# One group's search for the largest gates ahead of the last stage, three groups' inside its first 36 steps

### What is the reference?

```python
def _L1_ffn_ref(x, Wg, W1, b1, W2, b2):        # x: 64 x 247 x 128, normalised
    B, L, H, E, F, C = (8, 2048, 128, 8, 256, 2)
    b, l, h = x.shape
    k = min(max(int(l * C / e), 1), l)          # e = 8 experts, k = 61
    S = softmax(x @ Wg, axis=-1)
    St = swapaxes(S, 1, 2)
    G, I = top_k(St, k)                         # the 61 largest gates of each expert
    ex = take_along_axis(x[:, None], I[..., None], axis=2)
    hmid = gelu(einsum('bekh,ehf->bekf', ex, W1) + b1[None, :, None, :])
    out = einsum('bekf,efh->bekh', hmid, W2) + b2[None, :, None, :]
    vals = G[..., None] * out
    return zeros_like(x).at[arange(b)[:, None, None], I].add(vals)
```

### Which lines change?

Ahead of the last stage only the first group is searched. Group 1 is searched in steps 0 to 7 of the last stage, group 2 in steps 12 to 19, group 3 in steps 24 to 31: one round a step, its three instructions apart from each other in VectorE's order of the step (`highest`, `whose`, `strike`). In the steps 8, 20 and 32 the ranks are copied, in 9, 21 and 33 TensorE transposes them, in 10, 22 and 34 they are put into `slotcol`; SyncE writes the places to DRAM after its loads of steps 11, 23 and 35. The written-out part of the stage grows from 16 to 40 steps. All four groups' gates are copied out of PSUM at the start, into four buffers. GpSimd, no longer VectorE, clears `E_vt`.

```diff
--- before.py
+++ after.py
@@ -115,7 +115,8 @@
     SMALL, ROWS, ROUTE, MAIN = 9, 3, 7, 9
 
     U, LEAD, TAIL = 4, 8, 6
-    UE, LEADE, TAILE = 8, 16, 9
+    UE, LEADE, TAILE = 8, 40, 9
+    SPAN, RANKED = 12, 8
 
     with ExitStack() as ctx:
         def sb(name, shape, dt=F32):
@@ -175,7 +176,7 @@
         X_rstd = sb("X_rstd", [P, N, C])
         gates = sb("gates", [P, C, N * E])
         slotcol = sb("slotcol", [128, 2, N, NB])
-        T_ix = [sb(f"T_ix{s}", [128, KP], U32) for s in range(2)]
+        T_ix = sb("T_ix", [128, KP], U32)
         idxrows = nc.dram_tensor("idxrows", (N, E * K), F32).ap()
 
         taken = {}
@@ -241,10 +242,11 @@
                              "d_rstd2 d_x2 d_T2 d_xT2 d_L d_mx d_sub d_exp d_sum d_rcp2 d_S").split()]
         (t_mm, t_cp, t_id, t_mm2, t_slot, t_set) = [
             sem(s) for s in "t_mm t_cp t_id t_mm2 t_slot t_set".split()]
-        t_row = [sem(f"t_row{i}") for i in range(2)]
+        t_row = sem("t_row")
+        t_pad = sem("t_pad")
         e_col = sem("e_col")
         e_ix = [sem(f"e_ix{i}") for i in range(IXB)]
-        t_own = [sem(f"t_own{i}") for i in range(2)]
+        t_own = sem("t_own")
         (e_x, e_xh, e_xl, e_P, e_X, e_xe, e_PT, e_H, e_hm, e_V, e_v, e_VT, e_vt,
          e_O, e_o) = [
             sem(s) for s in ("e_x e_xh e_xl e_P e_X e_xe e_PT e_H e_hm e_V e_v e_VT "
@@ -364,12 +366,14 @@
 
         GB = 128 // E
         NG = (N + GB - 1) // GB
-        piece = carve(narrow)
-        T_s = [piece(128, T + 3) for _ in range(2)]
-        T_w = [piece(128, T + 3) for _ in range(2)]
-        T_m8 = [piece(128, KP) for _ in range(2)]
-        T_if = [piece(128, 2, KP) for _ in range(2)]
-        T_gf = [piece(128, 2, KP) for _ in range(2)]
+        assert LEADE >= SPAN * (NG - 1)
+        piece = carve(narrow, 4400)
+        T_w = piece(128, T + 3)
+        T_m8 = piece(128, KP)
+        T_if = piece(128, 2, KP)
+        T_gf = piece(128, 2, KP)
+        piece = carve(wide, 12800)
+        T_s = [piece(128, T + 3) for _ in range(NG)]
 
         piece = carve(wide)
         E_PT = [piece(128, NB, TP) for _ in range(2)]
@@ -423,19 +427,21 @@
             walk(sp, N, LEAD, U, 0, load)
 
 
-            for g in range(NG):
-                rows_g = min(GB, N - g * GB) * E
+            def ranks_out(g):
+                n = min(GB, N - g * GB)
                 sp.wait_ge(t_id, g + 1)
-                sp.dma_start(idxrows[g * GB:g * GB + rows_g // E, :].rearrange("b (e k) -> (b e) k", k=K),
-                             T_if[g % 2][0:rows_g, 0, 0:K]).then_inc(t_row[g % 2], 16)
-            for s in range(min(NG, 2)):
-                sp.wait_ge(t_row[s], 16 * ((NG - s + 1) // 2))
-            sp.wait_ge(t_slot, NG)
+                sp.dma_start(idxrows[g * GB:g * GB + n, :].rearrange("b (e k) -> (b e) k", k=K),
+                             T_if[0:n * E, 0, 0:K]).then_inc(t_row, 16)
+                sp.wait_ge(t_row, 16 * (g + 1))
+            ranks_out(0)
+            sp.wait_ge(t_slot, 1)
 
             def exchange(t, r):
                 if is_live(t, N):
                     wait(sp, e_P, C * (t - IXB + 1))
                     sp.dma_start(E_ix[r % IXB], rows(idxrows[t], P)).then_inc(e_ix[r % IXB], 16)
+                if isinstance(t, int) and t % SPAN == SPAN - 1 and 0 < (t + 1) // SPAN < NG:
+                    ranks_out((t + 1) // SPAN)
                 b = t - 13
                 if is_live(b, N):
                     s = (r - 13) % 2
@@ -565,8 +571,17 @@
             cruise(pool, N, LEAD, U, phase_d)
             finish(N, U, TAIL, phase_d)
 
+            pool.wait_ge(d_S, N)
+            pool.wait_ge(d_T2, N)
+            for s in range(2):
+                nc.gpsimd.memset(E_vt[s], 0.0).then_inc(t_set, 1)
+
             def phase_e(t, r):
                 if isinstance(t, int) and t == 0:
+                    pool.wait_ge(t_slot, 1)
+                if isinstance(t, int) and t == GB:
+                    pool.wait_ge(t_slot, min(2, NG))
+                if isinstance(t, int) and t == LEADE - 1:
                     pool.wait_ge(t_slot, NG)
                 b = t - 8
                 if is_live(b, N):
@@ -863,19 +878,21 @@
                     last = tr(bank[g % 2][0:rows_g, c * P:(c + 1) * P], gates[:, c, g * 128:g * 128 + rows_g],
                               ident[0:P, 0:P])
                 last.then_inc(t_mm, 1)
-            for g in range(NG):
-                rows_g = min(GB, N - g * GB) * E
+            def columns(g):
+                n = min(GB, N - g * GB) * E
                 pe.wait_ge(t_id, g + 1)
-                if g >= 2:
-                    pe.wait_ge(t_slot, g - 1)
+                wait(pe, t_slot, g)
                 for c, rank in enumerate((T_if, T_gf)):
-                    last = tr(bank[2 + g % 2][:, c * 128:c * 128 + rows_g],
-                              rank[g % 2][0:rows_g].rearrange("p c k -> p (c k)"), ident[0:rows_g, 0:rows_g])
+                    last = tr(bank[2][:, c * 128:c * 128 + n], rank[0:n].rearrange("p c k -> p (c k)"),
+                              ident[0:n, 0:n])
                 last.then_inc(t_mm2, 1)
+            columns(0)
 
             def phase_e(t, r):
                 if isinstance(t, int) and t == 0:
-                    pe.wait_ge(t_slot, NG)
+                    pe.wait_ge(t_slot, 1)
+                if isinstance(t, int) and t % SPAN == RANKED + 1 and 0 < t // SPAN + 1 < NG:
+                    columns(t // SPAN + 1)
                 b = t - 9
                 if is_live(b, N):
                     q = ((r - 9) % 8) // 4
@@ -1124,7 +1141,7 @@
 
             def phase_e(t, r):
                 if isinstance(t, int) and t == 0:
-                    act.wait_ge(t_slot, NG)
+                    act.wait_ge(t_slot, 1)
                 b = t - 1
                 if is_live(b, N):
                     act.wait_ge(e_x, b + 1)
@@ -1551,65 +1568,66 @@
 
             dve.wait_ge(d_S, N)
             dve.wait_ge(d_T2, N)
-            for s in range(2):
-                v.memset(T_if[s], -1.0)
-                v.memset(T_gf[s], 0.0)
-                v.memset(T_s[s], LOWEST).then_inc(t_set, 1)
-                v.memset(E_vt[s], 0.0).then_inc(t_set, 1)
-            dve.wait_ge(t_set, 4)
+            for g in range(NG):
+                v.memset(T_s[g][:, T:], LOWEST)
+            v.memset(T_if, -1.0)
+            v.memset(T_gf, 0.0).then_inc(t_pad, 1)
+            rounds = (K + 7) // 8
+            per_group = 3 * rounds - 1
+
+            for g in range(NG):
+                n = min(GB, N - g * GB) * E
+                dve.wait_ge(t_mm, g + 1)
+                v.tensor_copy(T_s[g][0:n, 0:T], bank[g % 2][0:n, 0:T]).then_inc(t_cp, 1)
+
+            def highest(g, k):
+                n, eight = min(GB, N - g * GB) * E, slice(8 * k, 8 * k + 8)
+                dve.wait_ge(t_cp, g + 1)
+                dve.wait_ge(t_pad, 1)
+                wait(dve, t_own, per_group * g + 3 * k)
+                v.max(T_m8[0:n, eight], (T_s[g] if k == 0 else T_w)[0:n, 0:T]).then_inc(t_own, 1)
+
+            def whose(g, k):
+                n, eight = min(GB, N - g * GB) * E, slice(8 * k, 8 * k + 8)
+                dve.wait_ge(t_own, per_group * g + 3 * k + 1)
+                v.max_index(T_ix[0:n, eight], T_m8[0:n, eight], (T_s[g] if k == 0 else T_w)[0:n, 0:T])\
+                    .then_inc(t_own, 1)
+
+            def strike(g, k):
+                n, eight = min(GB, N - g * GB) * E, slice(8 * k, 8 * k + 8)
+                if k < rounds - 1:
+                    dve.wait_ge(t_own, per_group * g + 3 * k + 2)
+                    v.match_replace(T_w[0:n], T_m8[0:n, eight], (T_s[g] if k == 0 else T_w)[0:n], CHOSEN)\
+                        .then_inc(t_own, 1)
+
+            def ranked(g):
+                n = min(GB, N - g * GB) * E
+                dve.wait_ge(t_own, per_group * (g + 1))
+                wait(dve, t_mm2, g)
+                wait(dve, t_row, 16 * g)
+                dve.wait_ge(t_pad, 1)
+                v.tensor_copy(T_if[0:n, :, 0:K], T_ix[0:n, 0:K].unsqueeze(1).broadcast_to([n, 2, K]))
+                v.tensor_copy(T_gf[0:n, :, 0:K], T_m8[0:n, 0:K].unsqueeze(1).broadcast_to([n, 2, K])).then_inc(t_id, 1)
 
             def slots_out(g):
                 n = min(GB, N - g * GB)
                 dve.wait_ge(t_mm2, g + 1)
-                ranked = bank[2 + g % 2][:, 0:2 * 128].rearrange("p (c b k w) -> p c b k w", c=2, k=NB, w=2)
+                order = bank[2][:, 0:2 * 128].rearrange("p (c b k w) -> p c b k w", c=2, k=NB, w=2)
                 for w in range(2):
                     part = slice(w * KP, (w + 1) * KP)
                     for c in range(2):
-                        last = v.tensor_copy(slotcol[part, c, g * GB:g * GB + n, :], ranked[part, c, 0:n, :, w])
+                        last = v.tensor_copy(slotcol[part, c, g * GB:g * GB + n, :], order[part, c, 0:n, :, w])
                 last.then_inc(t_slot, 1)
-            rounds = (K + 7) // 8
-            done = [0, 0]
```

(60 more changed lines are left out.)

### What did one profiled run look like?

One profiled execution on the slowest core, in us unless ns is written; L12 is line 12 of the kernel. 1 busy time (PEld: TensorE's weight loads), 2 busy tenths in 40 slices (PEclk: granted clock), 3 DMA queues, 4 the chain that ended last, 5 costly groups with the idle time before them and its releaser, 6 DMA issues.

```text
span 1707.0 us, 41081 instructions
## 1 busy us (share of the span) xinstructions
PE 1537.3 (90%) x9745; PEld 1279.9 (75%) x9745; DVE 1369.6 (80%) x5491; ACT 928.7 (54%) x2498; POOL 1163.8 (68%) x2066
## 2 busy tenths in 40 slices
PE   5999999999899989999999888888149999999997
PEld 4999999999788865555555567777138888888886
DVE  4999999999799959999999979999955656666552
ACT  1655655656577746667666667777024333433331
POOL 2777677676588846777777777776025777777777
PEclk8999999999999979999999999999559999999999
DMA  3211011010000000000000000000011111111100
GB/s 88 90 30 31 28 30 31 27 32 23 1 1 0 0 1 1 0 0 0 0 0 0 0 2 0 0 0 0 2 63 53 56 55 56 54 57 55 55 28 26
DMA packets 58428, 41.69 MB, mean 24 GB/s; under 512 B 3938, under 2 KB 57867, under 8 KB 58380
## 3 DMA queue, kind: packets, MB, share of 16 engines
q1 hardware_dynamic: 57304, 40.76, 7.6%
q10 hardware_dynamic: 1076, 0.37, 0.1%
HBM read 32.90 MB, written 8.22 MB: 24 GB/s over the span
## 4 chain that ended last, share of the span: by engine, by line
PE 66%; DVE 18%; issue 6%; ACT 4%; POOL 3%; DVEq 1%; DMA 1%; ACTq 0%; POOLq 0%; SPq 0%
PE bank L674 7%; PE bank L642 7%; PE bank L934 6%; PE bank L900 6%; PE bank L908 5%; PE bank L775 4%; PE bank L922 4%; PE bank L660 3%; PE bank L664 3%; PE bank L684 3%; PE bank L727 3%; ACT narrow L1064 3%; PE bank L782 2%; DVE wvo L1466 2%; DVE wide L1249 2%
## 5 line engine op out<-in xcount | busy, mean ns | idle before, releaser
L579 POOL TENSOR_SCALAR wide<-tokenrow,narrow 128x248 f32<-128x248 f32 x256 | 312.9, 1235 | 10.7 <-POOL narrow L576 9.1
L1140 ACT ACTIVATE narrow<-bank,cols 128x244 f32<-128x244 f32 x256 | 104.8, 460 | 249.2 <-PE bank L900 249.2
L1064 ACT ACTIVATE narrow<-bank,narrow 124x128 f32<-124x128 f32 x512 | 146.2, 374 | 110.3 <-PE bank L782 110.3
L1643 DVE TENSOR_SCALAR wide<-bank,cols 128x244 f32<-128x244 f32 x128 | 60.6, 473 | 163.3 <-PE bank L908 162.0
L775 PE MATMUL bank<-wx,narrow 128*124 128x512 f32 x256 | 127.9, 622 | 26.8 <-DVE wvo L1466 26.8
L674 PEld LDWEIGHTS bank<-wide 128*124 128x124 f32 x1024 | 123.1, 189 | 34.1 <-issue 29.3
L509 POOL TENSOR_TENSOR wide<-wide,narrow 124x512 f32<-124x512 f32 x128 | 130.4, 1040 | 9.2 <-DVE narrow L1291 9.2
L934 PEld LDWEIGHTS bank<-narrow,wide 128*124 128x124 f32 x1024 | 123.0, 189 | 8.6 <-DVE narrow L1626 3.8
L934 PE MATMUL bank<-narrow,wide 128*124 128x128 f32 x1024 | 124.2, 275 | 5.6 <-POOL wide L579 4.0
L674 PE MATMUL bank<-wide 128*124 128x128 f32 x1024 | 124.3, 275 | 4.3 <-ACT wide L977 4.3
L642 PE MATMUL bank<-wide 128*124 128x128 f32 x1024 | 124.0, 275 | 4.6 <-DVE wx L1226 4.6
(11 more groups left out here) (234 smaller groups left out, 4484.6 us busy)
## 6 DMA issues: line engine op xcount, KB each, us to landing
narrow<-idxrows SPq DMA_DIRECT2D x64, 236.4 KB
wide<-in_x_dram SPq DMA_DIRECT2D x64, 64.0 KB
wide<-in_x_dram SPq DMA_DIRECT2D x64, 62.0 KB
out_dram<-h SPq DMA_DIRECT2D x64, 62.0 KB
wide<-in_x_dram SPq DMA_DIRECT2D x64, 61.5 KB
out_dram<-h SPq DMA_DIRECT2D x64, 61.5 KB
w<-in_L_ffn_W_dram SPq DMA_DIRECT2D x1, 1024.0 KB
wide<-in_L_ffn_beta_w_dram SPq DMA_DIRECT2D x1, 512.0 KB
```

Of the source, the lines that this page charges most:

```text
L579: nc.gpsimd.tensor_scalar(E_PT[(r - 8) % 2][:, k, :], tokenrow[:, :], col[:, 0, k:k + 1], col[:, 1, k:k + 1], ALU.is_equal, ALU.mult).then ...
L1064: last = fn(C_t[:, c, e, :], bank[4 + 2 * c][0:P, e * D:(e + 1) * D], ACT.Copy, scale=C_c[s][:, c, E // 2 + e:E // 2 + e + 1])
L1140: fn(E_hm[k][:, f, :], bank[3 + k][:, f * Q4 * K:(f + 1) * Q4 * K], ACT.Gelu, bias=b1col[:, e0 + k, f:f + 1], scale=1.0).then_inc(e_hm, 1)
```

### What were the times without the change?

| | before |
|---|---|
| median of 3 runs | 1709.03 us (1705.9 to 1709.13) |
| the profiled execution's own time | 1708.81 us |
| its span | 1707.0 us |
| PE busy / DVE busy / ACT busy / POOL busy | 90% / 80% / 54% / 68% |
| mean granted clock of TensorE, 1 is full | 0.965 |

### Faster or slower?

The edit saved 1.6% of the run time.

| | before | after |
|---|---|---|
| median | 1707.86 us (4 runs, 1705.9 to 1709.13) | 1679.24 us (4 runs, 1678.44 to 1681.7) |
| ratio, 95% interval | | 0.9836 (0.9819 to 0.9853) |
| the profiled execution's span | 1707.0 us | 1679.9 us |
| mean granted clock of TensorE | 0.965 | 0.971 |

What follows compares the result with a forecast made beforehand. VectorE was taken to bound the stretch between the fourth and the last stage, TensorE the last stage. The sum was 1709.0 - 27 + 6 = 1688 us, taken as 1687, range 1680 to 1695.

Steps and rivals of the forecast that it cites:

- Ahead of the stage: Between the fourth and the last stage: 23.0 us replace 50.15 us, 27 us gained.
- what stays: Ahead of the last stage: one group's search, pads, fills, copies and the way to the first selection tile, 23.0 us.
- The rounds: One group's search ahead of the last stage: 23 scans and 15 value loads one after the other, 11.2 us.
- The fills and copies: Ahead of the last stage: pads, fills and four copies, partly waiting for TensorE's transposes, 3.7 us.
- The way from the ranks to the first tile: Ahead of the last stage: from the ranks to the first selection tile, stays at 8.1 us.
- The cost of the rounds in the stage: Last stage: 24 rounds of about 1.35 us in VectorE's order, mostly in idle time, give back 6 us.
- while the pipeline fills: Last stage's start: VectorE waits 1.71 us a step for ScalarE, so the rounds cost only about 1 us.
- every fourth: Last stage: in every fourth step TensorE waits for VectorE anyway, so a strike loses nothing there.
- The rival that would have cancelled the gain: Last stage: every round wholly on TensorE's path, 24 x 1.35 us = 32 us, time about 1714 us; slower 0.03.
- the price of the last stage: Last stage: about 1 us while filling plus 5 us in some 12 later steps, 6 us given back.
- the 0.21 us of idle time ahead of the gather's weight load: Steady step of the last stage: gather starts 0.2 us after the low part's subtraction ends, having waited for it.

### Why the gain was right and the time too high

The kernel was forecast at 1687 us (1680 to 1695) and took 1679.24: faster, as foretold, by 28.6 us where 22 were expected, and 0.8 us below the range.

**The main cause.** Three of four groups' searches left a stretch in which mostly VectorE alone worked. Between the end of one stage and the first selection tile of the next 50.2 us became 22.0, of which 23.9 are search (36.0 to 12.1 us). With the move alone undone and everything else of the change kept, the kernel took 1718.16 us, 39 us more than after and 0.6% more than before. So without the move there is no gain: the other parts together lose 10 us, because one group searched alone takes 12.1 us and one of two interleaved 9.0, with 1.9 us more between two groups. Against the interleaved search of before the move is worth about 20 us (23.9 less the 4.1 that the rounds cost inside the last stage); two other parts help as well, the fills that GpSimd took over with 3.5 us (6.09 to 2.63 ahead of the search, and 2.64 with the move undone) and the written-out steps with 2.1.

**Ahead of the stage: right, the gain 1.1 us too small.** 23.0 us were forecast for what stays, 21.9 were measured; part of that closeness is luck, as the errors of the terms have both signs. The rounds were put at 11.2 us and took 12.1 (the search behind each strike started 0.14 us after its end, where 0.04 had been put, and the value loads took 0.09 in place of 0.07). The fills and copies were put at 3.7 and took 2.6. The way from the ranks to the first tile was put at 8.1, as in before, and took 7.2.

**The cost of the rounds in the stage: the right mechanism, a size too large.** The forecast was that a strike right before the subtraction of the low part holds up TensorE's gather by 0.4 us in 12 steps, with 1 us more while the pipeline fills: 6 us. Without the 24 rounds the stretch from the first tile to the last subtraction was 4.1 us shorter. While the pipeline fills they cost 1.2 us, about as forecast: 0.4 ahead of the first subtraction and 0.4 in each of the last two steps. Later they cost 2.9 us where 5 had been put: about 0.30 us in each of ten steps, and nothing in every fourth, as foretold. Two of the 12 steps don't exist: the forecast counted 16 later strikes, but the eighth round of a group has none, so there are 14, four of them ahead of a fourth step. With the strike put where VectorE waits for TensorE anyway, the ten steps fell from 6.66 to 6.37 us and the kernel took 1675.92 us. So the instruction's place cost, not the load on VectorE. The rival that would have cancelled the gain, every round on TensorE's path with VectorE and GpSimd slowing each other, fell too: GpSimd's tile instruction took 1247 ns on average over the whole stage, before 1235.

**What failed: the price of the last stage.** The forecast let that stage grow by 6 us, all of it rounds; it grew by 2.06. Of the 3.9 us between, 1.9 are the rounds, 6 put and 4.1 measured, and 2.1 are a gain that the forecast put at nothing without a reason: the change lengthens the written-out part from 16 to 40 steps. With these 40 steps alone in the kernel before, the 24 steps that became straight code took 157.80 us in place of 159.91, and the kernel 1704.76 us against 1708.22.

Both go back in part to one row. The forecast took the 0.21 us of idle time ahead of the gather's weight load as proof that the gather waits for the subtraction. That row named "issue", and it stood in a step of the loop; written out, the same step doesn't have this gap. That the gather does wait for the subtraction when a strike stands ahead of it (0.40 us, named so in after) came out right without having been shown by that row. In a written-out step the load follows without a gap; a strike delays the subtraction by 0.39 us and costs 0.30, so about 0.1 us was to spare.

The Trainium skill's page "Advanced Engine Details and Errata", section "Control Flow Timing", gives about 51 ns for a branch and 108 ns for a compare and branch. By that (an estimate) a pass of eight steps would lose under 0.2 us at its end; here six of the eight steps lose about 0.12 us each, with the gap at the gather, so a branch once a pass isn't what the trace shows. Which part of the loop costs it (waits on a register's value, addresses worked out in the step) wasn't tried and stays open.

**The rest is not the change's, as far as shown.** The median of before was 1709.03 us when the forecast was made and 1707.86 in the comparison. In the one profile of before the last scatter ran at half the clock and took 3.56 us, in after and in the four other kernels it ran at full, with a tail of 49.0 to 49.1 us behind the last subtraction and not 50.6. Whether the loop in before brings this on, or chance, one profile can't tell.

The profiles add up. They lie 27.1 us apart, and the terms of the forecast gave 21.1 (its sum was 1688; the 1687 had no reason of its own). The 6.0 us between are 1.1 from ahead of the stage, 1.9 from the rounds, 2.1 from the written-out steps and 1.6 from that clock, less 0.7 because the stages before the search, the same in both kernels, ended later in after. The medians lie 28.6 us apart; the further 1.5 is within the spread of executions of one kernel (1678.44 to 1681.70 in after, whose profiled execution was the slowest of the four).

### What carries over to other kernels?

Work that only one engine can do, between two stages that keep the others busy, can be fed into the next stage in small pieces, as soon as the first piece is enough to start on: here 36 us of search became 12 us ahead and 4 us inside. Inside, each piece belongs where its engine already waits longer than the piece takes, here behind the normalisation (1.95 us of waiting) and not at the end of the step, ahead of what another engine is about to need. When a change also turns loop steps into straight code, that has a price of its own, here a gain of 2.1 us; read the gap's name in the trace ("issue" or an engine) before taking it for slack or for a dependence.

### What did the runs show of the hardware?

In this search neighbouring instructions of VectorE overlap when neither waits for the other, and a chain of waits takes that away. In before, with two groups interleaved, two `max` of 0.40 us each take 0.72 together, and two rounds start 2.18 us apart, 1.09 us a group:

```profile
1209.26 0.72 DVE L1585 MAX8 narrow<-narrow 128x8 f32<-128x247 f32 x2
...
1211.44 0.72 DVE L1585 MAX8 narrow<-narrow 128x8 f32<-128x247 f32 x2
```

In after, one group, each instruction waits for the one before, and a round takes 1.59 us, although no instruction lasts longer than about 0.42. The next `max` starts 0.14 us after the strike has ended:

```profile
1208.04 0.42 DVE L1588 MAX8 narrow<-narrow 128x8 f32<-128x247 f32 x1
...
1209.09 0.40 DVE L1600 MATCH_REPLACE8 narrow<-narrow 128x250 f32<-128x250 f32 x1
1209.63 0.42 DVE L1588 MAX8 narrow<-narrow 128x8 f32<-128x247 f32 x1
```

The Trainium skill's page "VectorE: DVE Perf Modes", section "The DRAIN you can't avoid", reports that eight copies took 13.88 us with a semaphore after each and the same with one after the last only. Here both kernels signal after each instruction, so the signal isn't what differs; waiting for the instruction right in front makes a round 0.5 us longer.

The same code up to the end of stage D ended between 1201.4 and 1203.8 us in the six profiles. It ended last in before and after (1203.1 and 1203.8 us), where TensorE's granted clock between 400 and 600 us was 0.98; in the four others it was 1.00. That spread alone is as large as the effects of single parts of this change, so they were read from steps and not from medians.
